# A layer of mixture of experts and attention: the first part as a software pipeline over blocks

### What does this kernel compute?

```python
B, T, C = 16, 256, 128                      # x: 16 sequences of 256 tokens, 128 channels, float32
xn = _layernorm(x)
out = x + attn(xn) + ffn(xn)

def ffn(x):                                 # 8 experts of hidden size 256, the best 2 of each token
    probs = softmax(xf @ w_router)
    top_vals, top_idx = top_k(probs, 2)
    gates = top_vals / sum(top_vals)
    y_e = (silu(xf @ w1[e]) * (xf @ w3[e])) @ w2[e]
    return sum over the two experts (gate * y_e) + (silu(xf @ sw1) * (xf @ sw3)) @ sw2   # shared expert

def attn(x):                                # 16 heads; three branches with a gate each
    nq, ckv = rms(x @ w_cq), rms(x @ w_ckv)
    # 1: causal, keys and values from ckv   2: 32 chosen tokens per sequence (top_k of x @ w_imp)
    # 3: causal, keys and values from x     out = (g0 * a1 + g1 * a2 + g2 * a3) @ w_proj
```

### What does the change do?

- The first part becomes a pipeline over blocks: in the queues of block f stand the shared expert of block f - 1 and the sum of block f - 2. x has four buffers instead of three, its split halves three instead of two. The layer norm of block f + 1 is applied within block f, ahead of its transposes.
- The table of the expert tiles is computed while the last blocks' shared experts are still to run. It uses another PSUM bank than the shared expert's result. The small weights of attention are loaded in blocks 5 and 6 instead of in the loop over tiles.
- The two weights of each token's experts are computed once for all blocks, in the loop over tiles, instead of per block.
- In attention GpSimd fetches a sequence's expert rows one step earlier and adds them in the fourth step instead of in the first step of the next sequence.
- Some tiles share memory with others, to make room for the buffers, with waits for that.

```diff
@@ -50,6 +50,8 @@
 NPACK = -(-NTILE // PACK)
 LAG = 9
 CHOOSE = ((1, 3, 5), 8, 12, 16, 20, 24)
+ROUNDED = ((1, 2), (3, 4), (5, 6), (7, 8))
+CLEARED = 4
 WEIGHTS = 40
 
 CONST_COLS = {}
@@ -171,7 +173,8 @@
             own.append(ctx.enter_context(nc.semaphore(name)))
             return own[-1]
 
-        XB = 3
+        XB = 4
+        XH = 3
         w13_raw = sb("w13_raw", [P, E1, 2, HID])
         w13 = sb("w13", [P, 2, E1, 2, HID], F32R)
         w2 = sb("w2", [P, E1, HC, C])
...
@@ -208,10 +211,10 @@
         run = [sb(f"run{i}", [P, NE]) for i in range(2)]
         first2 = sb("first2", [P, 2, NBLK * BT, NE])
         slot = sb("slot", [P, 2, NBLK * BT], U32)
-        gpart = sb("gpart", [P, 2, BT, NE])
-        gval = sb("gval", [P, 2, BT])
-        rs2 = sb("rs2", [P, BT])
-        rr2 = sb("rr2", [P, BT])
+        gpart = sqj[:, :, :].rearrange("p (j n) c -> p j (n c)", j=2).rearrange("p j (t e) -> p j t e", e=NE)
+        gval = sb("gval", [P, 2, NBLK * BT])
+        rs2 = sb("rs2", [P, NBLK * BT])
+        rr2 = sb("rr2", [P, NBLK * BT])
         place_e = sb("place_e", [P, BT, NE])
         spart = sb("spart", [P, 2, BT, NE])
         spos = sb("spos", [P, 2, NBLK * BT])
...
@@ -357,20 +361,6 @@
                 sp.wait_ge(s["zero_set"], 1)
                 for n in range(NTILE - TILES):
                     sp.dma_start(xs_v[NE * REG + n], zero[:, :]).then_inc(s["zero_out"], 16)
-                store_x(0)
-                for f in range(NBLK):
-                    if f + 1 < NBLK:
-                        store_x(f + 1)
-                    store_n(f)
-                    store_acc(f)
-                    if f + XB < NBLK:
-                        load_x(f + XB)
-
-                sp.wait_ge(s["pad_ready"], 1)
-                for e in range(NE):
-                    row = sp.value_load(pad_at[0:1, e:e + 1], min_val=0, max_val=NE * REG * P - P)
-                    sp.dma_start(xs_d[bass.ds(row, P), :], zero[:, :]).then_inc(s["pad_out"], 16)
-
                 wink = a["L0_attn_w_wink"].rearrange("p (h c) -> p h c", c=D)
                 weights = [(wraw[0:QL, :, 0:QR], group("L0_attn_w_dq_rope", QR)),
                            (wraw[QL:P, :, QR:RC], group("L0_attn_w_dv", HG * VH)),
@@ -380,6 +370,28 @@
                            (wkraw[:, :, QR:RC], group("L0_attn_w_winv", HG * VH))]
                 for g in range(G):
                     weights.append((wkraw[:, g, 0:QR].rearrange("p (h c) -> p h c", c=ROPE), wink[:, g * HG:(g + 1) * HG, NOPE:D]))
+
+                store_x(0)
+                for f in range(NBLK):
+                    if f >= 2:
+                        store_acc(f - 2)
+                        if f + 2 < NBLK:
+                            load_x(f + 2)
+                    if f + 1 < NBLK:
+                        store_x(f + 1)
+                    if f + 1 == NBLK:
+                        sp.wait_ge(s["pad_ready"], 1)
+                        for e in range(NE):
+                            row = sp.value_load(pad_at[0:1, e:e + 1], min_val=0, max_val=NE * REG * P - P)
+                            sp.dma_start(xs_d[bass.ds(row, P), :], zero[:, :]).then_inc(s["pad_out"], 16)
+                    store_n(f)
+                    if f == CLEARED + 1:
+                        sp.wait_ge(s["raw_zero"], 1)
+                    if f in (CLEARED + 1, CLEARED + 2):
+                        half = len(weights) // 2
+                        for dst, of in weights[:half] if f == CLEARED + 1 else weights[half:]:
+                            sp.dma_start(dst, of).then_inc(s["aw_in"], 16)
+                store_acc(NBLK - 2)
 
                 sp.wait_ge(s["xs_out"], 16 * (2 * NBLK * BT))
                 sp.wait_ge(s["pad_out"], 16 * NE)
@@ -391,22 +403,20 @@
                         if i >= RING:
                             sp.wait_ge(s["tx_ps"], i - RING + 1)
                         sp.dma_start(xin[:, i % RING, :], xs_v[bass.ds(at, 1)].rearrange("n p c -> p (n c)")).then_inc(tile_in[i % RING], 16)
+                    if i == RING - 1:
+                        store_acc(NBLK - 1)
                     if i >= LAG:
                         j = i - LAG
                         sp.wait_ge(s["ty_ready"], j + 1)
                         sp.dma_start(ys_v[j], ty[:, j % RING, :]).then_inc(ty_out[j % RING], 16)
-                        if j == 0:
-                            sp.wait_ge(s["raw_zero"], 1)
-                        if j % 2 == 0 and j // 2 < len(weights):
-                            dst, of = weights[j // 2]
-                            sp.dma_start(dst, of).then_inc(s["aw_in"], 16)
 
                 sp.wait_ge(s["ow_in"], 16 * (2 * G + 2))
                 for n in range(2):
-                    sp.wait_ge(xt_out[n], 16 * SPB * (NBLK // 2))
                     sp.wait_ge(nt_out[n], 16 * SPB * (NBLK // 2))
                     sp.wait_ge(kr_out[n], 16 * SPB * (NBLK // 2))
                     sp.wait_ge(acc_out[n], 16 * (NBLK // 2))
+                for n in range(XH):
+                    sp.wait_ge(xt_out[n], 16 * SPB * len(range(n, NBLK, XH)))
                 for n in range(RING):
                     sp.wait_ge(ty_out[n], 16 * len(range(n, NTILE, RING)))
 
@@ -425,9 +435,12 @@
                         for j in range(2):
                             nc.gpsimd.indirect_dma_start(xs_d[:, :], bass.IndirectOffsetOnAxis(ap=slot[:, j, tok(f, t):tok(f, t) + 1], axis=0),
                                                          xn_all[:, tok(f, t), :], None).then_inc(s["xs_out"], 16)
-                    rounding(f + 1)
-                pool.wait_ge(s["w_lo"], E1)
-                nc.gpsimd.memset(raw, 0.0).then_inc(s["raw_zero"], 1)
+                    if f < len(ROUNDED):
+                        for n in ROUNDED[f]:
+                            rounding(n)
+                    if f == CLEARED:
+                        pool.wait_ge(s["w_lo"], E1)
+                        nc.gpsimd.memset(raw, 0.0).then_inc(s["raw_zero"], 1)
 
                 pool.wait_ge(s["raw_zero"], 1)
                 pool.wait_ge(s["aw_in"], 16 * (G + 8))
...
@@ -510,27 +523,31 @@
                 act.wait_ge(const_in, 16)
                 norm_rstd(0)
                 norm_apply(0)
-                norm_rstd(1)
                 split_x(0)
-                norm_apply(1)
                 rounded(0)
-                for f in range(NBLK):
-                    if f:
-                        nc.scalar.preload_act_table_set("natural_log_exp_and_others")
-                    router_exp(f)
-                    squares(f, 0)
-                    if f + 1 < NBLK:
-                        split_x(f + 1)
-                    squares(f, 1)
-                    rms_exps(f)
-                    if f + 2 < NBLK:
-                        norm_rstd(f + 2)
-                    silus(f, 0)
-                    split_n(f)
-                    if f + 2 < NBLK:
-                        norm_apply(f + 2)
-                    silus(f, 1)
-                    rounded(f + 1)
+                for f in range(NBLK + 1):
+                    if f < NBLK:
+                        if f:
+                            nc.scalar.preload_act_table_set("natural_log_exp_and_others")
+                        if f + 1 < NBLK:
+                            norm_rstd(f + 1)
+                        router_exp(f)
+                        squares(f, 0)
+                        if f + 1 < NBLK:
+                            norm_apply(f + 1)
+                        squares(f, 1)
+                        rms_exps(f)
+                        if f + 1 < NBLK:
+                            split_x(f + 1)
+                    if f >= 1:
+                        silus(f - 1, 0)
+                    if f < len(ROUNDED):
+                        for n in ROUNDED[f]:
+                            rounded(n)
+                    if f < NBLK:
+                        split_n(f)
+                    if f >= 1:
+                        silus(f - 1, 1)
 
                 nc.scalar.preload_act_table_set("natural_log_exp_and_others")
                 act.wait_ge(s["gdiff"], 1)
...
@@ -652,22 +669,16 @@
                                             cst("jsel").unsqueeze(2).to_broadcast([P, 2, BT * NE]), ALU.is_equal).then_inc(s["rchain"], 1)
                     dve.wait_ge(s["picked_ready"], f + 1)
                     nc.vector.tensor_reduce(added[:, :], picked[:, :, :].rearrange("p t e -> p e t"), X, ALU.add).then_inc(s["rchain"], 1)
-                    dve.wait_ge(s["rchain"], f * 16 + 9)
+                    dve.wait_ge(s["rchain"], f * 12 + 9)
                     nc.vector.tensor_tensor(run[(f + 1) % 2][:, :], run[f % 2][:, :], added[:, :], ALU.add).then_inc(s["run_ready"], 1)
-                    chain(f, 10, nc.vector.tensor_tensor(gpart[:, :, :, :].rearrange("p j t e -> p j (t e)"), first2[:, :, tok(f), :].rearrange("p j t e -> p j (t e)"),
```

(165 more changed lines are left out.)

2 lines of the change are left out of this document (1 added, 1 removed).

### What does the profiler show before the change?

The page is one execution under the profiler, slowest core; times in us unless marked ns, Lnnn a source line. Parts: engine busy times, 40 slices in busy tenths (PEclk is TensorE's granted clock), DMA queues, the critical chain, the costliest instruction groups (busy, mean ns, idle before and its releaser), DMA issues.

```text
span 1521.2 us, 41277 instructions
## 1 busy us (share of the span) xinstructions
PE 1337.8 (88%) x12036; PEld 1052.9 (69%) x12036; DVE 1168.6 (77%) x4289; ACT 912.5 (60%) x2430; POOL 777.4 (51%) x1209
## 2 busy tenths in 40 slices
PE   4546579977999999999999999999999999999997
PEld 4445457854777777777777777777777777777775
DVE  3555564437898888888888888888888888888883
ACT  4455344635666666666666666666666666666664
POOL 2334501204565656555565656565656555565654
PEclk9677789989999999999999999999999999999998
DMA  8233333224101010101010100101010101010100
GB/s 248 86 99 111 99 86 94 79 82 111 27 21 40 11 39 8 41 6 43 7 41 18 29 22 25 31 16 39 9 39 8 41 5 43 7 41 19 29 14 10
DMA packets 108258, 69.32 MB, mean 46 GB/s; under 512 B 31489, under 2 KB 99073, under 8 KB 108129
## 3 DMA queue, kind: packets, MB, share of 16 engines
q1 hardware_dynamic: 104032, 59.62, 14.2%
q0 software_dynamic: 4096, 8.40, 1.8%
HBM read 39.92 MB, written 27.66 MB: 44 GB/s over the span
## 4 chain that ended last, share of the span: by engine, by line
PE 30%; DVE 25%; issue 11%; ACT 10%; DVEq 1%; POOL 0%; SPq 0%; DMA 0%; ACTq 0%; POOLq 0%
PE av L1397 6%; DVE junk L1728 5%; DVE kw L1695 5%; DVE qt L1690 5%; ACT qt L1570 5%; PE pj L1244 5%; PE dn L1397 4%; PE sc L1370 3%; PE mx L1413 2%; DVE qb L1685 2%; ACT vw L1530 2%; PE sc L1371 1%; PE mx L1320 1%; PE mx L1356 1%; DVE mtok L1747 1%
## 5 line engine op out<-in xcount | busy, mean ns | idle before, releaser
L1890 POOL TENSOR_SCALAR_AFFINE_SELECT prob<-prob 128x256 f32<-128x256 f32 x512 | 226.6, 466 | 379.8 <-ACT prob L1575 379.8
L1728 DVE CUSTOM_DVE_ANT_0 junk<-mx,const 128x128 bf16<-128x128 f32 (+1 forms) x1024 | 303.2, 352 | 15.5 <-PE mx L1321 14.9
L1575 ACT ACTIVATE prob<-sc 128x384 f32<-128x384 f32 x512 | 235.0, 484 | 121.1 <-PE sc L1371 118.0
L1570 ACT COPY qt<-mx 32x256 f32<-32x256 f32 x256 | 92.6, 362 | 184.3 <-PE mx L1356 179.6
L1370 PE MATMUL sc<-qt,k 128*128 128x256 f32 x512 | 164.4, 403 | 16.1 <-ACT prob L1575 14.5
L1370 PE MATMUL sc<-qt,kw 128*128 128x256 f32 x512 | 156.9, 388 | 0.0
L1882 POOL TENSOR_TENSOR tok_k<-rcos_k,rsin_k 128x256 f32<-128x256 f32 x128 | 118.2, 944 | 53.5 <-DVE rsin_k L1671 53.5
L1690 DVE COPY qt<-pj 32x256 f32<-32x256 f32 x256 | 107.9, 421 | 13.7 <-PE pj L1250 5.8
L1695 DVE COPY kw<-pj 32x256 f32<-32x256 f32 x256 | 107.9, 422 | 8.0
L1765 DVE SCALAR_TENSOR_TENSOR o<-mx,gcur,rden 128x256 f32<-128x256 f32 x64 | 31.0, 484 | 106.8 <-ACT rden L1553 55.5
L1397 PE MATMUL dn<-prob,const 128*32 128x256 f32 (+1 forms) x2048 | 111.3, 332 | 0.2 <-POOL prob L1890 0.2
(11 more groups left out here) (249 smaller groups left out, 3556.2 us busy)
## 6 DMA issues: line engine op xcount, KB each, us to landing
xin<-xs_d SPq DMA_DIRECT2D x71, 64.0 KB, 1.8
ys_d<-ty SPq DMA_DIRECT2D x71, 64.0 KB, 1.7
xt_d<-xhl SPq DMA_DIRECT2D x16, 256.0 KB, 2.6
nt_d<-nhl SPq DMA_DIRECT2D x16, 256.0 KB, 2.9
a_nt<-nt_d SPq DMA_DIRECT2D x16, 256.0 KB, 2.8
a_nk<-nt_d SPq DMA_DIRECT2D x16, 256.0 KB, 2.7
a_xt<-xt_d SPq DMA_DIRECT2D x16, 256.0 KB, 2.7
vc<-vs_d SPq DMA_DIRECT2D x256, 4.0 KB
```

The costliest lines, as they stand in the source:

```text
L1570: nc.scalar.copy(qt[g % 2][D:P, i, :], mx[0][i * 32:(i + 1) * 32, 0:T]).then_inc(s["mrow"], 1)
L1575: nc.scalar.activation(prob[g % 2][:, i, j, :], sc[:, j, 0:TQ], ACT.Exp, scale=SCALE).then_inc(s["exp_done"], 1)
L1728: nc.vector.tensor_tensor_reduce(out=junk[:, n, 0:width], in0=bank[:, at:at + width], in1=cst("mask")[:, T - width:T], scale=1.0, scalar=- ...
L1890: ins = nc.gpsimd.affine_select(out=at[j], in_=at[j], compare_op=ALU.is_ge, fill=0.0, base=0, pattern=[[0, 2], [1, P]], channel_multiplier=-1)
```

### What were the times without the change?

| | |
|---|---|
| time, median of 3 runs | 1524.36 us (1521.07 to 1525.91) |
| profiled execution | 1522.94 us, span 1521.2 us |
| PE busy | 1337.8 us (88%) |
| DVE busy | 1168.6 us (77%) |
| ACT busy | 912.5 us (60%) |
| POOL busy | 777.4 us (51%) |
| moved by DMA | 69.32 MB, mean 46 GB/s |

### What was expected?

The prediction took a round trip of waits per block, with no engine full, to bound the first 196 us. From 1524.4 us it took 40 for the block loop and added 2 for the tile loop: 1486 us, range 1475 to 1501.

### Did it help?

| | before | after |
|---|---|---|
| time, median | 1524.85 us (4 runs, 1521.07 to 1525.91) | 1464.62 us (4 runs, 1463.45 to 1466.75) |
| profiled execution, span | 1521.2 us | 1462.0 us |
| DVE busy | 1168.6 us | 1166.6 us |
| PE busy | 1337.8 us | 1326.3 us |

The account below looks back on a forecast made before the run.

Parts of the forecast that it names:

- the round trip of waits: First 196 us: no engine is full; a block is bound by waits from router through projections and shared expert to next router.
- the waits for x: Block loop: seven waits total 25.6 us; the five outside the kernel's start, put at 20 us, go with a fourth buffer.
- the moved GpSimd additions: Fourth part, attention: moving them gains nothing, since the masks wait for ACT, 379.8 us in total, and GpSimd is ahead.
- The term that failed: the period: Block loop: period falls from 21.4 us to 15.7 us, so seven take 110 us, 40 saved.
- A term that was left out: Experts' weights: leave each block, return as about 2 us of DVE work in the tile loop; 2 us charged.
- The drain: Eighth exponential to first tile transpose, 29.73 us: tile table leaves, one more block of shared expert enters, no net gain.
- The rival, the clock: Block loop, raised after the measurement: part of the gain could be the granted clock, up from 0.75 to 0.91; no chance given.

### Why was the prediction right about the direction and wrong about the size?

**The main cause.** The change saved 60 us because DVE and ACT, which carry the round trip of a block (from its router over PE and back to the next router), hardly stand and wait any more. In the loop over the eight blocks ACT is busy as long as before (74.1 and 73.8 us) and so by the profile is DVE (75.6 and 75.4, though 10.8 us of the latter are stalls beside GpSimd). DVE's idle time fell from 74.0 to 17.8 us, and the period of a block from 21.4 to 13.3 us. The loop saved 56.5 us in three parts. The fourth x buffer alone took 22.1 us out of it (kernel 1501.85 us). Computing the experts' weights once, added to that, took another 6.5 us (kernel 1499.04 us, since the tile loop gave 3.7 us back). The remaining 27.9 us are the new order in the queues, the shared expert one block behind and its sum two, with what belongs to it. This last number is a difference between two kernels; the parts of the new order (shared expert, sum, place of the layer norm and of the low half of x, times of GpSimd's subtractions) were not run one by one.

What the order removed can be read in the waits. These are those of the block loop in the kernel that had only the fourth x buffer:

```profile
ACT rex L476 <- DVE rd L607: 21.8, 8, 3.3
...
PE pn L878 <- DVE picked L650: 19.9, 6, 3.5
DVE nhl L676 <- ACT nhl L499: 18.8, 7, 2.9
DVE acc L688 <- PE py L900: 15.1, 7, 2.2
...
DVE hid L682 <- ACT silu L507: 13.6, 8, 2.2
```

and these in the changed kernel:

```profile
DVE mean_off L608 <- ACT rstd L468: 5.8, 6, 1.7
DVE hid L692 <- ACT silu L519: 5.1, 6, 1.3
...
DVE nhl L686 <- ACT nhl L511: 3.1, 3, 1.8
ACT rex L488 <- DVE rd L623: 2.3, 1, 2.3
```

DVE's three waits for the sum, the norms and the SiLUs, 47.5 us, became 8.2; a wait of 5.8 us for the layer norm's scale (`rstd`) is new, DVE's longest now. The wait for the sum is gone from the loop: the product that feeds it ends 2.6 us before DVE gets there (at 70.17 and 72.73 us in the fifth block), and the next router no longer stands behind it.

**What was right.** The forecast named the round trip of waits as what bounds a block, and the waits for x as about 20 us of it: the five in the loop were 20.0 us, and the fourth buffer alone took 22.1 us from the loop. It said that the moved GpSimd additions would gain nothing: from the first to the last projection, attention took 1137.7 and 1137.5 us. GpSimd still waits 388 us in total for ACT there.

**The term that failed: the period.** The forecast put it at 15.7 us, for 40 us saved in the loop (39.7 unrounded); it is 13.3 us, for 56.5. Of the 16.8 us between them 2.1 are the buffer (22.1 for 20), 8.2 the order (27.9 where the forecast had 19.7) and 6.5 the experts' weights (where it had nothing). The forecast reasoned that PE's 11 to 13 busy us a block stand in one chain with router, norms and SiLUs, of which only part overlaps. More of it overlaps. In the fifth block of the changed kernel the shared expert's second product and the first half of the next one run while DVE works on the router. Of PE's work only the projection (1.62 us), the transposes (0.63 and 0.60) and one half of the shared expert (1.63) stand in the chain, 4.5 us in all, with a SiLU and a table load on ACT. The better estimate was in the trace of the kernel before: DVE and ACT were busy 9.1 to 10.8 us a block, and PE's 11 to 13 us stood at a granted clock of 0.72 (in the sixth block of the changed kernel it is busy 9.5 us at 1.00). The last block, with neither a stall nor a slow projection, took 11.5 us; the period of 13.3 is more, with waits, stalls and slow projections left in it.

**A term that was left out.** The five DVE instructions for the experts' weights, 1.1 us a block in the middle of the round trip, were only charged as a cost of 2 us in the tile loop. Their removal was worth 6.5 us in the block loop, and their cost was 3.7 us. The cost was larger because in the joined burst PE waited for DVE for 4.0 us in one piece, where it had been 1.7, and the granted clock then fell:

```profile
150.00 0.45 PE L1017 MATMUL px<-const,xin 128*128 128x128 f32 x1 [4.04 <-DVE txhl L835]
...
151.37 1.63 PE L1024 MATMUL ph<-w,txhl 128*128 x3
```

The same product had taken 0.95 us just ahead of the wait. The Trainium skill, "TensorE: Matmul & The Clock Gate", in "What's actually happening", says that the default state of the array is throttled and that activity releases it; this trace agrees: behind the wait two such products took 1.63 and 1.56 us, the next ones 0.94. With the burst taken apart, the stretch from the first tile to attention fell from 143.8 to 138.6 us in a single run, of which 2.8 us stand at the burst and the tiles behind it. 1.9 us stand ahead of it: three early products were already slow in the changed kernel, and no run shows why.

**The drain.** The forecast saw no net gain, with the table leaving and one more block of shared expert entering at equal price. The drain, from the last router to the first tile, gained 4.7 us (29.7 to 25.0), and 7.3 us against the kernel with the old order that had the buffer and the joined weights (32.3). What the traces show in its place is a chain over DMA, not the table's own work. Before, the counts of rows per expert wait for the last block's sum. Only with them can the eight stores start that clear the padding rows, the first tile is loaded when they have landed, at 193.8 us, and it is transposed at 195.7:

```profile
183.78 8.01 SPq L372 DMA_DIRECT2D xs_d<-zero  x8
```

```profile
SPq L387 <- DMA xs_d<-zero: 1.1, 1, 1.1
```

After, the counts no longer wait for that sum, so the stores and the tile loads go out while the last shared expert is still being computed (its last product runs from 130.6 us, and the first tile is transposed at 133.6):

```profile
115.92 8.09 SPq L386 DMA_DIRECT2D xs_d<-zero  x8
...
128.24 3.70 SPq L405 DMA_DIRECT2D xin<-xs_d  x4
```

In the kernel before, one table instruction on 128x8 elements also took 3.94 us instead of 0.23, beside a GpSimd memset of 3.94 us. It cost this stage nothing: the table was ready at 190.8 us, before the stores had landed. That the stores are the cause is read from these traces; no run moved them alone.

**The rival, the clock.** The granted clock in the block loop rose from 0.75 to 0.91, and four of the seven projections fell from 3.06 to 1.62 us. The change brought that about, but it explains little of the gain. Two runs show it with all of PE's work in place. In a run whose block loop has the code of the changed kernel, five projections were slow instead of three; the loop took 93.6 us instead of 93.1, and two blocks with a slow projection had the same periods (14.06 and 14.04 us) as with a fast one. With GpSimd's long subtractions left out all seven were slow; that loop took 97.5 us, still 23.5 us less than the 121.0 of the old order with the buffer and the joined weights, whose projections were as slow. Of the blocks compared only the last, where no stall covers the projection, was faster for a fast one: 11.5 us against 13.0 us. With two thirds of the shared expert's first products left out, the projections were slow too (549 ns a matmul) and the loop took 94.4 us, but there the missing work may have made up for the clock. With PE's gaps filled by idle matmuls in the old order the mean clock rose from 0.81 to 0.89, and the loop took 126.9 instead of 127.5 us; the projections themselves stayed slow in it. Whether the old order would gain from fast projections is open; its one block with a fast one was 1.7 us shorter.

### What carries over to other kernels?

When a loop is bound by a round trip and no engine is full, take the busiest engine's time per round as the floor of the pipelined period (10.8 us here, on ACT, for a period of 13.3; PE's time is to be read with its clock), add the waits that remain, and list which products run beside the round trip instead of adding up every engine's work. Price what leaves the round trip as carefully as what enters elsewhere, small chained instructions too. At the seam between two stages follow the stores that must land before the next loads, not only the instructions. A burst moved into a loop that keeps PE full can cost more than its length: one wait of 4.0 us was followed by half the clock, and waits of 1.8 and 1.1 us with the burst in two pieces were not.

### What did the runs show of the hardware that was not expected?

- A DVE instruction that reads two SBUF tiles stands still while GpSimd subtracts two others: the sum of the rotated keys took 2.57 us instead of 0.41, ending 0.3 us after GpSimd's. Beside a GpSimd memset the same instruction took its 0.41 us, but short DVE instructions with one SBUF input and an SBUF output took 2.69, 3.94 and 4.35 us instead of 0.17 to 0.23. The profile counts this as busy: 10.8 of the 75.4 busy us of DVE in the changed kernel's block loop (four times 1.8 to 2.2, once 2.5) are such stalls. The Trainium skill, "SBUF — State Buffer", in "SBUF: two separate sides", has DVE and GpSimd share one pair of ports under an exclusive lock held for the whole instruction, for a DVE instruction with two SBUF inputs only against a GpSimd one that reads SBUF; the trace agrees (2.57 us beside the subtraction, 0.41 beside the memset).
- A mean clock says little of one instruction. With PE filled to a mean of 0.89, the projection of most blocks still took 2.6 to 3.06 us, where the positions a few microseconds before it ran at the full clock; ahead of it PE had waited 1.9 us for DVE.
- Two delays side by side hide each other. The stalled DVE sum (2.2 us longer) and the slow projection (1.4 us longer) stand before the same transposes, and removing the stall, with the projection slow again, gave 0.4 us in that block, as making the projection fast beside the stall gave nothing (14.03 and 14.04 us). With both short the last block took 11.5 us, with the projection slow 13.0.
